# Setup loads reordered, weight quantisation moved behind the first norm, and three buffers for the experts' cast down weights

### What is the reference?

```python
x = x + L0_xattn(layernorm(x), ctx, Wq, Wk, Wv, Wo)           # 16 heads of 64, 256 context rows
x = x + L0_attn(layernorm(x), ...)                            # rope, 16 heads of 16
x = x + L0_ffn(layernorm(x), norm1_w, w1, ..., norm2_w, w2)   # bitlinear, weights quantised:
    # scale = 1 / clip(mean(abs(w)), 1e-5); w_q = clip(round(w * scale), -1, 1) / scale
x = x + L1_xattn(ctx, ctx, layernorm(x), mask, ...)
x = x + L1_attn(layernorm(x), ...)                            # alibi
x = x + L1_ffn(layernorm(x), gate_w, bias, W1, W3, W2, sw1, sw3, sw2)
    # top 4 of 32 experts per token, at most C = 256 rows an expert, D = 256, I = 128:
    xe = zeros((E, C, D)).at[eid, posc].add(Xrep)             # the rows scattered to the experts
    h = silu(einsum('ecd,edi->eci', xe, W1)) * einsum('ecd,edi->eci', xe, W3)
    ye = einsum('eci,eid->ecd', h, W2)
    out = (ye[eid, posc] * gate).sum(k) + shared_expert(X)
```

### Which lines change?

The load of tile 0 and those of the ternary weights (`raw`, 2 MB), of the identity and of two projections (2 MB) are issued first, each group with a semaphore of its own, then the context of tile 0 (1 MB), then all other constants. VectorE normalises tile 0 and only then quantises; the small set-up products and copies (`late`) stand behind the first round of the pipeline. The zero rows of `expert_in` are no longer written by ScalarE's queue in the setup but by SyncE's from a constant in DRAM, in rounds 1 and 2; those of `out_odd` go to rounds 3 and 4. Each wait for a constant moves to its first use. In the expert stage the cast of the down weights goes to one of three buffers instead of two, so that it waits for the down product three experts back, and the cast of the up weights waits for the up product two back.

```diff
+            load_x(Tile(0))
+            for dst, src in raw_loads:
+                sp.dma_start(dst, src).then_inc(s_raw, 16)
+            for dst, src in first:
+                sp.dma_start(dst, src).then_inc(s_first, 16)
+            load_context(Tile(0))
             for dst, src in once:
                 sp.dma_start(dst, src).then_inc(s_once, 16)
...
+                if 1 <= t.c <= 2:
+                    for n in range(E // 2 * (t.c - 1), E // 2 * t.c):
+                        sp.dma_start(expert_in[bass.ts(n, CAP), :], a["c_zero_rows"]).then_inc(s_zero, 16)
...
-            pe.wait_ge(s_once, 16 * len(once))
-            pe.wait_ge(s_diag, 16 * len(diag_loads))
-            pe.wait_ge(s_setup_pool, 9)
+            pe.wait_ge(s_setup_pool, 8)
             pe.wait_ge(s_setup_dve, 2)
...
-            pe.wait_ge(s_setup_dve, 14)
-            pe.wait_ge(s_setup_act, 3)
...
             def a_qp(t, c, g):
+                if t.c == 0 and (c, g) == (0, 0):
+                    act.wait_ge(s_setup_dve, 11)
...
-            for n in range(E * CAP // (4 * P)):
-                act.dma_start(zero_rows[n], hid[:]).then_inc(s_zero, 16)
...
+            def quantise_weights():
+                dve.wait_ge(s_raw, 16 * len(raw_loads))
...
+            a_ln, a_norm = norm(front, stA, lambda t: xa[:, t.par, :], lambda t: xnA[:], a_ready)
+
+            def a_nx(t):
+                a_norm(t)
+                if t.c == 0:
+                    quantise_weights()
...
             def expert_weights(e):
                 p = e.par
                 dve.wait_ge(ex_w_in[p], 16 * 3 * (e.c // 2 + 1))
+                if e.back(3).exists:
+                    dve.wait_ge(ex_down_ps.sem, ex_down_ps.at(e.back(3), 0))
+                dve.tensor_copy(ex_w2f[:, e.c % 3, :], ex_w2[:, p, :])
                 if e.back(2).exists:
-                    dve.wait_ge(ex_down_ps.sem, ex_down_ps.at(e.back(2), 0))
-                dve.tensor_copy(ex_w2f[:, p, :], ex_w2[:, p, :])
+                    dve.wait_ge(ex_up_ps.sem, ex_up_ps.at(e.back(2), 0))
                 dve.tensor_copy(ex_w13f[:, p], ex_w13[:, p]).then_inc(ex_weights.sem, 1)
```

More of the change, by code:

```diff
@@ L59, with __init__ @@
 class Tile:
-    def __init__(self, c, i=None):
-        self.c, self.i = c, i
-        self.par = c % 2
+    def __init__(self, c):
+        self.c, self.par = c, c % 2
     def back(self, n):
-        return Tile(self.c - n, self.i)
+        return Tile(self.c - n)
     @property
     def exists(self):
-        return self.i is not None or self.c >= 0
+        return self.c >= 0
     def count(self, per_tile, k):
-        v = self.c * per_tile + k
-        return v if self.i is None else self.i * (2 * per_tile) + v
+        return self.c * per_tile + k
     def loads(self):
-        v = 16 * (self.c // 2 + 1)
-        return v if self.i is None else self.i * 16 + v
+        return 16 * (self.c // 2 + 1)
     def landed(self, n):
-        return self.loads() * n if self.i is None else self.i * (16 * n) + 16 * n * (self.c // 2 + 1)
+        return self.loads() * n
     def row(self):
-        return self.c if self.i is None else self.i * 2 + self.c
+        return self.c
 class Chain:
@@ L241, in build, with const @@
         once = []
-        def const(name, shape, src, dt=F32):
+        first, raw_loads = [], []
+        def const(name, shape, src, dt=F32, loads=once):
             t = sb(name, shape, dt)
-            once.append((t[:], src))
+            loads.append((t[:], src))
             return t
@@ L258, in chunked @@
             return w.rearrange("(c p) n -> p c n", p=P)
-        ident = const("ident", [P, P], a["c_ident"])
+        ident = const("ident", [P, P], a["c_ident"], loads=first)
         head_mask = const("head_mask", [P, 4], a["c_head_mask"])
@@ L268, in build @@
         alibi = const("alibi", [P, H * S], a["c_alibi"])
-        wq = const("wq", [P, DC, H * DH], chunked(a["L0_xattn_Wq"]))
-        wkT = const("wkT", [P, PAIRS, D], chunked(a["L0_xattn_WkT"]))
+        wq = const("wq", [P, DC, H * DH], chunked(a["L0_xattn_Wq"]), loads=first)
+        wkT = const("wkT", [P, PAIRS, D], chunked(a["L0_xattn_WkT"]), loads=first)
         wv = const("wv", [P, DC, H * DH], chunked(a["L0_xattn_Wv"]))
@@ L340, in build @@
         down_raw = raw[:, DC * FF:2 * DC * FF].rearrange("p (c n) -> p c n", n=D)
-        once.append((up_raw, chunked(a["L0_ffn_w1T"])))
-        once.append((down_raw, chunked(a["L0_ffn_w2T"])))
+        raw_loads.append((up_raw, chunked(a["L0_ffn_w1T"])))
+        raw_loads.append((down_raw, chunked(a["L0_ffn_w2T"])))
         xb = sb("xb", [P, 2, D])
@@ L406, in build @@
         s_once, s_diag, s_zero = sem("s_once"), sem("s_diag"), sem("s_zero")
+        s_first, s_raw = sem("s_first"), sem("s_raw")
         s_tables = sem("s_tables")
@@ L422, in build @@
         late = Area(cxT[:].rearrange("p u c b k -> p (u c b k)"))
-        ex_w13f, ex_w2f = late.cut(2, DC, 2 * EI), late.cut(2, D)
+        ex_w13f, ex_w2f = late.cut(2, DC, 2 * EI), late.cut(3, D)
         sum_in = [v[:, n * 2048:(n + 1) * 2048].rearrange("p (m n) -> p m n", m=2)
@@ L472, in added, with run @@
             return 16 * KC * (e.c // ADDERS + 1)
-        def run(eng, order, stages, extra=None):
+        def run(eng, order, stages, extra=None, late=None):
             def body(t):
@@ L478, in body @@
                     tile = t.back(behind)
-                    if tile.exists and (tile.i is not None or tile.c < TILES):
+                    if tile.exists and tile.c < TILES:
                         stages[name](tile, *args)
@@ L484, in run @@
                 body(Tile(c))
+                if c == 0 and late is not None:
+                    late()
         def unit(u):
@@ L499, in _, with load_x, load_context @@
         def _(sp):
+            def load_x(t):
+                sp.dma_start(xa[:, t.par, :], a["x"][bass.ts(t.row(), P), :]).then_inc(in_x[t.par], 16)
+            def load_context(t):
+                p = t.par
+                samples = bass.ts(t.row(), 2)
+                sp.dma_start(cx[:, p], a["ctx"][samples].rearrange("b (k p) d -> p (b k) d", p=P)).then_inc(in_cx[p], 16)
+                for b in range(2):
+                    sp.dma_start(cxT[:, p, :, b, :], a["ctxT"][t.row() * 2 + b].rearrange("(c p) k -> p c k", p=P)
+                                 ).then_inc(in_cx[p], 16)
+            load_x(Tile(0))
[4 more added lines that the diff above has]
+            load_context(Tile(0))
             for dst, src in once:
@@ L510, in load @@
             def load(t):
-                p = t.par
-                samples = bass.ts(t.row(), 2)
                 if t.back(2).exists:
                     sp.wait_ge(tail.sem, tail.at(t.back(2), "x1"))
[L516 to L520, removed]
+                load_x(t)
+                load_context(t)
             def load_masked(t):
@@ L551, in traffic @@
             def traffic(t):
-                if t.exists and (t.i is not None or t.c < TILES):
+                if t.exists and 1 <= t.c < TILES:
                     load(t)
                 masked_tile, stored = t.back(2), t.back(5)
-                if masked_tile.exists and (t.i is not None or masked_tile.c < TILES):
+                if masked_tile.exists and masked_tile.c < TILES:
                     load_masked(masked_tile)
-                if stored.exists and (t.i is not None or stored.c < TILES):
+                if stored.exists and stored.c < TILES:
                     store(stored)
-                if t.i is None and t.c == TILES + 1:
+                if t.c == TILES + 1:
                     sp.wait_ge(tail.sem, tail.at(Tile(TILES - 1), "x1"))
@@ L562, in traffic @@
                     load_weights(Tile(1))
-                if t.i is None and 1 <= t.c <= 5:
-                    for n in range(4 * (t.c - 1), min(4 * t.c, TILES * P // CAP + 1)):
+                if 1 <= t.c <= 2:
+                    for n in range(E // 2 * (t.c - 1), E // 2 * t.c):
+                        sp.dma_start(expert_in[bass.ts(n, CAP), :], a["c_zero_rows"]).then_inc(s_zero, 16)
+                if 3 <= t.c <= 4:
+                    for n in range(9 * (t.c - 3), min(9 * (t.c - 2), TILES * P // CAP + 1)):
                         sp.dma_start(out_odd[bass.ts(n, CAP), :], a["c_zero_rows"]).then_inc(s_tables, 16)
@@ L611, in mm, with late @@
                 return pe.matmul(out, lhsT, rhs, start=first, stop=last, **kw)
-            pe.wait_ge(s_once, 16 * len(once))
-            pe.wait_ge(s_diag, 16 * len(diag_loads))
-            pe.wait_ge(s_setup_pool, 9)
+            pe.wait_ge(s_setup_pool, 8)
             pe.wait_ge(s_setup_dve, 2)
[L617 to L621, removed]
-            pe.wait_ge(s_setup_dve, 14)
-            pe.wait_ge(s_setup_act, 3)
+            mm(psD[:, 0, 0:2], ones[:], wsum[:], True, True).then_inc(s_setup_pe, 1)
+            def late():
+                pe.wait_ge(s_once, 16 * len(once))
+                pe.wait_ge(s_diag, 16 * len(diag_loads))
```

(65 more changed lines are left out.)

### What did one profiled run look like?

One profiled execution on the slowest core, in us unless ns is written; L12 is line 12 of the kernel. 1 busy time (PEld: TensorE's weight loads), 2 busy tenths in 40 slices (PEclk: granted clock), 3 DMA queues, 4 the chain that ended last, 5 costly groups with the idle time before them and its releaser, 6 DMA issues.

```text
span 3205.8 us, 59792 instructions
## 1 busy us (share of the span) xinstructions
PE 2865.0 (89%) x23432; PEld 2305.0 (72%) x23432; DVE 1933.7 (60%) x5751; ACT 1793.8 (56%) x4740; POOL 671.8 (21%) x749
## 2 busy tenths in 40 slices
PE   1789999999999999999999999999999999966573
PEld 1567778777777777787777777777777877744352
DVE  2245666666666666666666666666666666653474
ACT  0346666666666666666666666666666666632131
POOL 0001211122222222222111122222222221131363
PEclk9999999999999999999999999999999999975797
DMA  8101110111111111111100111111111110000487
GB/s 290 45 19 45 44 36 21 37 38 36 36 36 37 36 36 35 35 35 35 31 12 28 35 35 34 35 35 35 34 35 34 34 34 16 19 26 2 83 151 210
DMA packets 163721, 151.53 MB, mean 47 GB/s; under 512 B 46281, under 2 KB 156039, under 8 KB 163152
## 3 DMA queue, kind: packets, MB, share of 16 engines
q1 hardware_dynamic: 140528, 122.95, 12.6%
q0 software_dynamic: 19456, 12.19, 2.7%
q10 hardware_dynamic: 3456, 12.58, 1.0%
HBM read 118.72 MB, written 46.86 MB: 52 GB/s over the span
## 4 chain that ended last, share of the span: by engine, by line
PE 81%; DVE 9%; ACT 3%; issue 2%; SPq 2%; POOL 1%; DMA 1%; POOLq 0%; DVEq 0%
PE psS L611 21%; PE psW L611 21%; PE psC L611 11%; PE psB L611 9%; PE psD L611 7%; PE psD L842 4%; PE psW L680 4%; DVE qk L1669 2%; DVE qk L1321 1%; ACT hid L1058 1%; PE psC L732 1%; PE psB L732 1%; SPq L501 1%; DVE prTA L1316 1%; DMA cxT<-out_odd 1%
## 5 line engine op out<-in xcount | busy, mean ns | idle before, releaser
L611 PE MATMUL psW<-prTA,cx 128*128 128x256 f32 x2048 | 493.9, 384 | 16.7 <-ACT prTA L952 16.7
L611 PE MATMUL psS<-cxT,qk 128*128 128x256 f32 x2048 | 492.3, 383 | 15.6 <-DVE qk L1321 13.7
L611 PEld LDWEIGHTS psW<-prTA,cx 128*128 128x128 f32 x2048 | 378.8, 190 | 78.6 <-ACT prTA L952 24.9
L611 PEld LDWEIGHTS psS<-cxT,qk 128*128 128x128 f32 x2048 | 369.7, 190 | 73.8 <-DVE qk L1321 21.4
L1326 DVE TENSOR_REDUCE smA<-psS 128x2 f32<-128x512 f32 x256 | 176.7, 690 | 293.8 <-PE psS L611 293.8
L981 ACT ACTIVATE prA<-psS,smA 128x256 f32<-128x256 f32 x512 | 237.2, 468 | 206.6 <-DVE smA L1326 203.1
L1178 POOL TENSOR_TENSOR stB<-stB,neg_half 128x1 f32<-128x1 f32 x128 | 71.1, 555 | 1331.0 <-DVE stB L1301 1063.5
L1081 ACT ACTIVATE prD<-prD,smD 128x256 f32<-128x256 f32 x512 | 253.1, 500 | 9.5 <-DVE smD L1514 9.1
L1514 DVE CUSTOM_DVE_ANT_0 prD<-psD,mask_add 128x256 f32<-128x256 f32 x512 | 190.4, 419 | 110.8 <-issue 110.7
L988 ACT ACTIVATE prA<-prA,smA 128x256 f32<-128x256 f32 x512 | 231.9, 509 | 0.2 <-DVE smA L1331 0.2
L952 ACT ACTIVATE prTA<-psW 128x512 f32<-128x512 f32 x256 | 154.1, 602 | 132.3 <-PE psW L680 132.3
(11 more groups left out here) (266 smaller groups left out, 6118.9 us busy)
## 6 DMA issues: line engine op xcount, KB each, us to landing
cx<-in_ctx SPq DMA_DIRECT2D x32, 512.0 KB, 5.7
cxT<-in_ctxT SPq DMA_DIRECT2D x64, 256.0 KB, 6.3
cxD<-in_ctx SPq DMA_DIRECT2D x32, 512.0 KB
cxTD<-in_ctxT SPq DMA_DIRECT2D x64, 256.0 KB
expert_in<-hid ACTq DMA_DIRECT2D x16, 512.0 KB, 5.3
mask<-in_mask SPq DMA_DIRECT2D x64, 128.0 KB, 2.7
qk<-expert_in SPq DMA_DIRECT2D x32, 256.0 KB, 3.8
cx<-in_L_ffn_W SPq DMA_DIRECT2D x96, 64.0 KB, 2.1
```

The costliest lines, as they stand in the source:

```text
L611: return pe.matmul(out, lhsT, rhs, start=first, stop=last, **kw)
```

### What were the times without the change?

| | |
|---|---|
| time, median of 3 runs | 3209.44 us (3208.49 to 3218.01) |
| profiled execution: its own time, its span | 3207.88 us, 3205.8 us |
| mean granted TensorE clock | 0.968 of full speed |
| busy: PE, DVE, ACT, POOL | 89%, 60%, 56%, 21% of the span |
| PE share of the chain that ended last | 81% |
| PE busy in tenths, first and last five of 40 slices (80.1 us each) | 1 7 8 9 9 ... 6 6 5 7 3 |
| bytes moved at 10 to 20 us of the setup | 368 GB/s |
| DMA queues' time at 3080 to 3110 us (expert stage), shares of 16 engines | indirect adds 47.0%, the other loads 36.9% |

### What was predicted before the run?

The matrix engine sets the pace between setup and experts, untouched; setup delays the start, and GpSimd, add landings and DMA queues limit the experts. 3209 - 50 - 12 = 3147 us, range 3126 to 3164.

### Did it help?

New time over old: 0.9756, so faster.

The kernel took 3132.68 us (median of 4 runs, 3129.01 to 3138.09) against 3209.57 us before (median of 4, 3208.49 to 3218.01): a ratio of 0.9756, 95% interval 0.9734 to 0.9778, 77 us less. The forecast was 3147 us with a range of 3126 to 3164. The profiled execution took 3138.09 us, the slowest of the four, with a span of 3136.0 us and a mean granted clock of 0.963; that of before had 3205.8 us and 0.968. The 69.8 us between these two spans lie as follows (times read from the two timelines; a stretch ends where the next begins).

The account below looks back on a forecast made before the run.

Parts of the forecast that it names:

- 50 and 12: Forecast gains in us: first tile's query eviction earlier (73.7 - 23), and 30 experts at 0.4 each in the expert stage.
- the path that set it: Start, VectorE: weights landed by about 9 us, reductions 4.6, small product about 1, rest of quantisation 8.1; 23 us.
- The other path, TensorE's: Start: projections land by about 15 us, tile 0's turn and queries need about 7.5, also ending at about 23.
- 4.4 us an expert: Expert stage: third buffer removes VectorE's 1.29 us wait, but other limits leave about 4.4 instead of 4.82 us.
- The first two bounds: Expert stage: an add lands 4.9 us after issue, before the next but one expert's rows; GpSimd idles only 1.44 us.
- all of the shift reaches the end: Whole pipeline hangs on the first tile, so the start's shift of about 50 us shortens the total in full.
- The strongest way to a slower kernel: Long pipeline: TensorE, started earlier, gets clock 0.94 instead of 0.968, ending at about 3230 us; slower given 0.02.

### Why the prediction held as a whole and missed in two of its terms

**The main cause of the 77 us is the setup that no longer stands ahead of the pipeline, and behind it the experts' third buffer.** With the setup's part of the change alone (loads in order of use, quantisation behind the first norm, zero rows and small products later) the kernel took 3160.66 us, 49 less; with the three buffers for the experts' down weights alone 3184.49 us, 25 less. The forecast had 50 and 12. The pieces of the setup's part were not tried one by one.

**The start came out as forecast, on the path that set it.** The forecast had VectorE's first work on tile 0's queries at 23 us instead of 73.69, behind the landing of the 2 MB to be quantised (about 9 us) and the quantisation. The weights landed at 9.59 us and the eviction came at 22.85: 50.84 us earlier. No wait of the first tile's stretch ended on one of the loads that were pushed back. The other path, TensorE's, was put at 23 us too, with 7.5 us for the tile's turn and queries; they took 6.2 (15.38 to 21.58 us). That moved nothing at the eviction, but TensorE paused 2.00 us for it where it had paused 0.78.

**The experts were mis-sized.** The prediction expected 4.4 us an expert instead of 4.82, 12 us in all, because an add must land before the rows of the next but one expert may be scaled, because GpSimd had only 1.44 us of idle time, and because the DMA engines were 84% taken. The first two bounds were the right ones, but no sum stood behind the 4.4. A round of two experts is 1.84 us for the first add, then the second one's landing, then 1.2 us for ScalarE's scaling with its hand-overs. The profile's time to landing, 4.9 us before, runs from the start of the issue, which gives 4.0 us an expert; counted from the issue's end, 1.54 us later, it would give 4.7, and the 4.4 lies between the two. With the 4.3 to 5.2 us of the kernel after, the sum is 3.7 to 4.1. Measured were 3.91, and 27.3 us in the stage in place of 12. GpSimd's two issues with their gaps, 2 x (1.54 + 0.30) = 3.69 us, are now nearly the floor: in the rounds with a short landing it had only those 0.30 us of idle time. The DMA engines' share rose to 0.93 at 2975 to 3094 us and did not hold the stage at 4.4.

**That all of the shift reaches the end, as nothing between setup and experts is touched, was wrong.** From tile 0's query eviction to tile 2's the profiled execution took 153.73 us where it had taken 142.57, so 11.2 us were given back. The small setup products that moved into the pipeline are 1.09 us of it. The rest goes with the clock: TensorE, which now starts at 14 us, paused 2.00 us between tile 0's queries and its next products, since VectorE was still quantising; from 26 us on the granted clock was 0.50, it came back for 44 to 46 us, fell once more, and stayed up only from 50 us. At 104 to 112 us it was 0.57 on average; TensorE's busy time in the stretch of the second tile rose by 2.6 us with the same number of products, which fits the 2.4 us that this stretch lost.

With the other loads held back, so that the queues were quiet, the clock fell all the same; with the pauses filled by products that nobody reads it stayed at 1.00 beside 270 to 370 GB/s of loads. So the fall at 26 us needs no loads and goes with TensorE's own pauses; whether the filling or the delay of 1.6 us that came with it kept the clock up was not separated, and the second fall was not tried by itself. The Trainium skill, "TensorE: Matmul & The Clock Gate", section "Part 1: The HAM clock gate", says that the gate follows how busy the array has recently been; the run with the filled pauses agrees, 1.00 against 0.50. The strongest way to a slower kernel that the prediction named, less clock in the long pipeline, did not come: from tile 2's query eviction to the last tile's scatter the two kernels differ by 0.1 us in 2768.

**Another 2.7 us of the profiled execution go with the clock, and not with the change as such.** Between the last scatters and the first add of the experts TensorE's granted clock came back earlier than before (1.00 against 0.63 in the last 5 to 8 us). With the same change but the later loads held back this stretch took 29.30 us, as in the kernel before (29.35).

What stays open: how much of the clock's fall the timed runs paid. The profiled execution was the slowest of the four; the others took 3129 to 3133 us at a mean clock of 0.966 to 0.967 instead of 0.963, which suggests that they gave back less. The gains of the start and the experts alone, 3209.57 - 50.84 - 27.27, would leave 3131.5 us, and with the 2.7 us 3128.8; the median lies 1 to 4 us above (an estimate of what they gave back). The kernel with the filled pauses had nearly the same median, 3131.83 us.

So the forecast, 14 us too high, had two misses of opposite sign: 13 to 15 us too little for the experts, and nothing for what the first two tiles gave back, 11.2 us in the profiled execution and by the estimate above 1 to 4 in the timed ones. That the second hid a part of the first is luck.

### What carries over to other kernels?

A setup that one engine must finish before the first tile stands in the time with its whole length (51 us of 74 could go here); order its loads by first use, and sum every path to the first tile's first wait: the one that set the time here came out within 0.2 us, and the gap to the other is a pause of its engine. Where a buffer's release is taken out of a loop, write down every other round of the loop as a sum of rows, with the start from which a landing is counted: the slowest of them is the new period. When work is moved to the front of TensorE's program, look at the pauses that it leaves there, because here a pause of 2 us was followed by 16 us at half clock.

### What did the runs show of the hardware that was not expected?

- A fall of the clock can last: behind a pause of 2.00 us TensorE ran at 0.50 from 26 to 42 us, although it was busy for 3.2 to 4.9 us of every 6 us from 20 to 44 us.
- A pause alone does not decide it. In the kernel before TensorE was busy for 3.54 of the 8 us from 84 to 92 us, with pauses of 1.84 and 2.63 us, and the granted clock stayed at 1.00 there: eight products of 128x256 took 1.99 us at 86.08 us, and 3.78 us in the kernel after at 33.86 us, under 0.50. Why it fell in the one stretch and not in the other is open.
- The granted clock reads 1.00 from the start, but the first 16 query products took 3.25 us (3.78 before) where the next 16 took 1.95 (2.81 before) and the first 16 of a later tile 2.05. At the start of a program the length of the products may tell more than that column.
- The clock's level at the start of the expert stage, behind some 17 us without a product, differed between executions: the same eight products took 1.89 us or 3.62 us, and the stretch before the first add 26.2 to 26.7 us or 29.3.
